# Two experts' inputs weighed ahead of the state loop and six inside it, and a gate moved to VectorE

## The diff under test

For the last batch, `weigh` is called for experts 0 and 1 in the prologue, and for experts 2 to 7 in the state loop, in every second step, behind GpSimd's product with B. The product of y and the gate of the batch before goes from GpSimd to VectorE and stands later in the order. `sres` goes: x1 gets a buffer for each batch, and the normalized form enters the experts' sum as a product with the identity on TensorE. In `TAIL`, the step `xpad` goes ahead of `g_second` and `gexp`, `taps_1` ahead of `weights`, and `z` and `ztanh` ahead of `taps_2`.

```diff
-B_PROLOGUE = (("xn2T", "sres"), ("zn",), ("znT", "gates"), ...
+B_PROLOGUE = (("xn2T",), ("zn",), ("znT", "gates"), ...
...
 TAIL = ("w2", "w1", "w1", "xn2T", "s2_16", "zn", "gates", "g_copy", "s2_17", "b_epi0", "si", "znT",
-        "si", "g_first", "b_epi1", "xmT", "xi", "mg", "g_second", "gexp", "xpad", "w1", "sres", "weights", "w_rows", "taps_1",
-        "wT", "ztanh", "taps_2", "w2", "z", "w3", "w1", "mg", "sz", "taps_3", "w3", "conv_tanh", "w2", "si", "w2", "si", "xs",
-        "mg", "dt", "xp", "dt_abs", "w3", "mg", "w3", "dt_exp", "dt_log", "b_out", "delta", "u")
+        "si", "g_first", "xmT", "xi", "mg", "xpad", "g_second", "b_epi1", "taps_1", "gexp", "w1", "weights", "wT", "w_rows", "z", "ztanh",
+        "taps_2", "w2", "w3", "mg", "sz", "taps_3", "w3", "w1", "conv_tanh", "w2", "si", "w2", "si", "xs", "mg",
+        "dt", "xp", "dt_abs", "w3", "mg", "w3", "dt_exp", "dt_log", "b_out", "delta", "u")
...
-        x1 = sb("x1", [P, NT, DM])
+        x1 = [sb(f"x1_{a}", [P, NT, DM]) for a in range(NB)]
...
-        sres = sb("sres", [P, NT, DM])
...
# GpSimd
-            def gate_y(b):
-                pool.wait_ge(y_added.sem, y_added.now(b, NS))
-                pool.wait_ge(y_summed.sem, y_summed.now(b, NS))
-                pool.tensor_tensor(flat(yz), flat(y), flat(sz), ALU.mult).then_inc(yz_ready.sem, 1)
...
-                    elif kind == "b_epi1":
-                        gate_y(b - 1)
-                    elif kind == "b_pro" and n == "sres":
-                        pool.wait_ge(xn2_ready.sem, xn2_ready.now(b, 1))
-                        pool.tensor_tensor(sum_of(b)[:], x1[:], xn2[:], ALU.add).then_inc(sres_ready.sem, 1)
...
                     elif kind == "b_pro" and n == "taps_2" and b == LAST:
-                        for e in range(NE):
+                        for e in range(2):
                             weigh(e, b)
                     elif kind == "s2" and n <= NS:
                         if n >= 1:
                             add_y(n - 1, b)
                         if n + 1 < NS and b == LAST:
                             times_B(n + 1, b)
+                        if b == LAST and n % 2 == 0 and n // 2 + 2 < NE:
+                            weigh(n // 2 + 2, b)
...
# TensorE, in m2 and in late_w3
+                    if b == LAST and k == 0:
+                        pe.matmul(YB[:], ident[:], xn2T[b][:], start=False, stop=False)
...
# VectorE
+            def gate_y(b):
+                dve.wait_ge(y_added.sem, y_added.now(b, NS))
+                dve.wait_ge(y_summed.sem, y_summed.now(b, NS))
+                dve.tensor_tensor(flat(yz), flat(y), flat(sz), ALU.mult).then_inc(yz_ready.sem, 1)
...
             def b_experts(b):
                 dve.wait_ge(experts_turned, 1)
-                dve.wait_ge(sres_ready.sem, sres_ready.now(b, 1))
-                dve.tensor_tensor(sres_all, E_tail[:], sres_all, ALU.add).then_inc(experts_added, 1)
+                dve.tensor_tensor(x1_all, E_tail[:], x1_all, ALU.add).then_inc(experts_added, 1)
```

More of the change, by code:

```diff
@@ L53 @@
 GATES_PER_STEP = 4
-B_PROLOGUE = (("xn2T", "sres"), ("zn",), ("znT", "gates"), ("xmT", "g_copy"), ("xi", "g_first"), ("xpad", "g_second"),
+B_PROLOGUE = (("xn2T",), ("zn",), ("znT", "gates"), ("xmT", "g_copy"), ("xi", "g_first"), ("xpad", "g_second"),
         ("taps_1", "gexp", "z"), ("taps_2", "ztanh"), ("taps_3",), ("conv_tanh", "weights", "sz"), (), ("xs",), ("dt", "xp"),
@@ L347, in program @@
         zn_ready = Sem("zn_ready", 1)
-        sres_ready = Sem("sres_ready", 1)
         h1_full = Sem("h1_full", len(h1_uses))
@@ L498, in program @@
         Y_tail = H2
-        sum_of = lambda b: x1 if b == LAST else sres
         E_tail, O_tail = YB, (*LG, *TP)
@@ L1255, in m2 @@
                     pe.matmul(YB[:], W3T[:, k // 2, k % 2, :], m_g[:, k % 2, :], start=(k == 0), stop=False)
+                    if k == 0:
+                        pe.matmul(YB[:], ident[:], xn2T[b][:], start=False, stop=False)
             def late_w2(j):
@@ L1547, in a_epi2 @@
                 dve.wait_ge(xres_ready.sem, xres_ready.now(a, 1))
-                if a:
-                    dve.wait_ge(sres_ready.sem, sres_ready.before(a))
-                dve.tensor_tensor(x1.rearrange("p t d -> p (t d)"), tp_bank("x1", a)[:], xres.rearrange("p t d -> p (t d)"),
+                dve.tensor_tensor(x1[a].rearrange("p t d -> p (t d)"), tp_bank("x1", a)[:], xres.rearrange("p t d -> p (t d)"),
                                   ALU.add).then_inc(tp_sem("x1", a), 1)
@@ L1585, in x1_stats @@
                 dve.wait_ge(tp_sem("x1", b), tp_done("x1", b))
-                stats(x1, stat_b, mom_b, var_sb_b, c, var_b)
+                stats(x1[b], stat_b, mom_b, var_sb_b, c, var_b)
             def x1_norm(b):
                 dve.wait_ge(rstd_b.sem, rstd_b.now(b, 1))
-                norm(xn2, x1, mom_b, rstd_sb_b, xn2_ready)
+                norm(xn2, x1[b], mom_b, rstd_sb_b, xn2_ready)
             def b_pro(n, b, c):
@@ L1738, in b_epi3 @@
                     dve.wait_ge(out_stored.sem, out_stored.before(b))
-                dve.wait_ge(sres_ready.sem, sres_ready.now(b, 1))
-                dve.tensor_tensor(xo.rearrange("p t d -> p (t d)"), E_tail[:], sres.rearrange("p t d -> p (t d)"),
+                dve.tensor_tensor(xo.rearrange("p t d -> p (t d)"), E_tail[:], x1[b].rearrange("p t d -> p (t d)"),
                                   ALU.add).then_inc(out_ready.sem, 1)
@@ L1762, in b_store @@
                     dve.wait_ge(out_product, t + 1)
-                    dve.tensor_tensor(xo[:, t, :], O_tail[t][:, 0:P], sum_of(b)[:, t, :], ALU.add).then_inc(out_ready.sem, 1)
-            sres_all = sum_of(LAST).rearrange("p t d -> p (t d)")
+                    dve.tensor_tensor(xo[:, t, :], O_tail[t][:, 0:P], x1[b][:, t, :], ALU.add).then_inc(out_ready.sem, 1)
+            x1_all = x1[LAST].rearrange("p t d -> p (t d)")
             first = []
@@ L1827, in walk @@
                         s2(n, b - 1)
+                    elif kind == "b_epi1":
+                        gate_y(b - 1)
                     elif kind == "b_epi2":
```

## The program it belongs to

```python
x = x1
xn = _layernorm(x)
x = x + ssm(xn) + experts(xn)

# ssm: (returns out + residual, the residual being xn)
y = scan(dA, dBx, C) + xs * D          # h = dA * h + dBx, y = sum over states of h * C
y = y * silu(z)
out = y @ out_w.T + xn

# experts:
for e in range(8):
    w_e = sum(probs * (top_i == e))
    g = silu(xn @ W1[e].T) * (xn @ W2[e].T)
    out = out + (g @ W3[e].T) * w_e[..., None]
```

## Where the time went without the edit

| What | us |
| --- | --- |
| Time, median of 3 runs (lowest to highest) | 438.04 (437.48 to 438.55) |
| The profiled execution: time | 437.83 |
| The profiled execution: span of the slowest core | 436.0 |
| VectorE busy in the span | 356.1 |
| TensorE busy (products) | 328.9 |
| ScalarE busy | 217.6 |
| GpSimd busy | 177.6 |

### One profiled run, no edit

How to read it: one execution, slowest core, us unless ns; L and a number is a source line. 1 busy time by engine, 2 the same in 40 slices (tenths; PEclk the granted TensorE clock), 3 DMA queues, 4 the chain that set the end, 5 groups by cost and what they waited for, 6 DMA issues and landing times.

```text
span 436.0 us, 3819 instructions; the slowest of 8 cores (432.6 to 436.0 us)
## 1 busy us (share of the span) xinstructions
PE 328.9 (75%) x1131; PEld 183.7 (42%) x1131; DVE 356.1 (82%) x537; ACT 217.6 (50%) x402; POOL 177.6 (41%) x131
## 2 busy tenths in 40 slices
PE   0888899888979869787898878913268647788776
PEld 0655566455457445444554443410223222233234
DVE  2399256867166777999998999999888899999996
ACT  1367667577238668663865666311035433433430
POOL 2038221488022014364221322251330967677771
PEclk9999999999969969996999999868569969999999
DMA  7900000000000000532534456522006375445200
GB/s 208 315 1 3 24 0 2 0 2 1 0 2 2 0 0 9 106 110 49 83 81 78 82 62 98 110 59 48 0 2 149 107 185 150 115 102 124 65 1 25
DMA packets 14661, 27.88 MB, mean 64 GB/s; under 512 B 1824, under 2 KB 3168, under 8 KB 14256
## 3 DMA queue, kind: packets, MB, share of 16 engines
q1 hardware_dynamic: 13584, 26.96, 27.0%
q10 hardware_dynamic: 1056, 0.67, 0.5%
HBM read 26.94 MB, written 0.69 MB: 63 GB/s over the span
## 4 chain that ended last, share of the span: by engine, by line
DVE 39%; PE 27%; issue 16%; POOL 7%; ACT 5%; DMA 5%; DVEq 0%; SPq 0%; POOLq 0%; ACTq 0%
DVE hst L1715 12%; PE bank L1154 6%; DVE hst L1726 4%; PE bank L1077 4%; PE bank L1069 3%; PE bank L1071 3%; PE bank L1070 3%; DVE m_g L1672 3%; POOL xs L677 3%; DMA BCs<-rows 3%; DVE xs L1707 2%; DVE neg_max L1522 2%; DMA VO<-in_attn_o 2%; PE bank L1116 2%; DVE hst L1576 1%
## 5 line engine op out<-in xcount | busy, mean ns | idle before, releaser
L677 POOL TENSOR_TENSOR xs<-xs,hst 128x512 f32<-128x512 f32 x32 | 41.7, 1302 | 105.8 <-DVE hst L1726 105.8
L1154 PE MATMUL bank<-PT,VO 128*128 128x512 f32 x128 | 66.6, 610 | 2.5 <-ACT PT L792 2.5
L1522 DVE TENSOR_REDUCE neg_max<-bank 128x1 f32<-128x512 f32 x64 | 43.8, 685 | 19.8 <-PE bank L1071 19.1
L840 ACT ACTIVATE Pb<-bank,neg_max 128x512 f32<-128x512 f32 x64 | 44.3, 691 | 29.5 <-DVE neg_max L1522 29.5
L665 POOL TENSOR_TENSOR Pb<-Pb,rsum 128x512 f32<-128x512 f32 x22 | 27.8, 1266 | 59.2 <-DVE rsum L1527 59.2
L1077 PE MATMUL bank<-ident,Pb 128*128 128x128 f32 x256 | 39.9, 279 | 15.1 <-DVE GT_lo L1488 12.0
L1069 PE MATMUL bank<-xnT_hi,GT_hi 128*128 128x512 f32 x64 | 43.9, 686 | 4.7 <-ACT Pb L840 3.1
L1077 PEld LDWEIGHTS bank<-ident,Pb 128*128 128x128 f32 x256 | 31.9, 145 | 33.3 <-issue 26.3
L1715 DVE TENSOR_TENSOR_SCAN hst<-dA,dBx 128x1024 f32<-128x1024 f32 x16 | 42.1, 2631 | 0.0
L792 ACT ACTIVATE PT<-bank 128x512 f32<-128x512 f32 x64 | 38.1, 596 | 5.5 <-PE bank L1077 5.3
L1715 DVE TENSOR_TENSOR_SCAN hst<-bank,dBx 128x1024 f32<-128x1024 f32 x16 | 36.4, 2277 | 0.0
(11 more groups left out here) (236 smaller groups left out, 723.6 us busy)
## 6 DMA issues: line engine op xcount, KB each, us to landing
BCs<-rows SPq DMA_DIRECT2D x26, 512.0 KB, 6.3
Pb<-rows SPq DMA_DIRECT2D x6, 512.0 KB, 5.1
wB<-rows SPq DMA_DIRECT2D x8, 256.0 KB, 5.0
PT<-rows SPq DMA_DIRECT2D x8, 256.0 KB, 6.7
W1T<-in_W SPq DMA_DIRECT2D x1, 1024.0 KB, 8.9
W2T<-in_W SPq DMA_DIRECT2D x1, 1024.0 KB, 12.0
W3T<-in_W SPq DMA_DIRECT2D x1, 1024.0 KB, 14.0
VO<-in_attn_q SPq DMA_DIRECT2D x1, 576.0 KB, 6.7
```

Of the source, the lines that this page charges most:

```text
L677: pool.tensor_tensor(y[:, 1, :], y[:, 1, :], hst[:, k % 2, 1, :], ALU.add).then_inc(y_added.sem, 1)
L840: act.activation(Pb[:, p % 4, :], lg_bank(f"s{p}", a)[:], ACT.Exp, bias=neg_max[:, p % 4:p % 4 + 1], accum_out=psum_row[:, p % 4:p % 4 + 1 ...
L1154: ins = pe.matmul(YA[:], VO[:, m, h * P:(h + 1) * P], PT[:, h % 2, m, :], start=(h == 0 and m == 0), stop=(h == NH - 1 and m == NT - 1))
L1522: dve.tensor_reduce(neg_max[:, s % 4:s % 4 + 1], lg_bank(f"s{s}", a)[:], AX.X, ALU.max, negate=True).then_inc(max_ready.sem, 1)
```

## A guess before measuring

VectorE was taken to set the pace in the last batch. With 5 us lost in the loop, 3 won in the prologue and the turn at zero, about 2 us slower: 439.8 us, range 437.0 to 442.2.

## Measured

The edit cost 2.4% of the run time.

| What | Before, us | After, us |
| --- | --- | --- |
| Time, median (lowest to highest) | 437.92 (437.48 to 438.55) | 448.42 (447.69 to 456.45) |
| The profiled execution: time | 437.83 | 447.69 |
| The profiled execution: span of the core on the page | 436.0 | 445.3 |
| VectorE busy in the span | 356.1 | 357.9 |
| TensorE busy (products) | 328.9 | 336.7 |

The change makes the kernel slower: the ratio is 1.0236, with a 95% interval of 1.0216 to 1.0255, some 10.5 us. The experiments ran on two chips on which in nearly every execution some cores, of the kernel before too (452.23 us on both), took some 15 us more at a lower TensorE clock; in the traces these cores are late at x1 already, and from x1 on their stretches are like those of the other cores, so I compare the kernels from that point, as means of the eight cores of each profiled execution.

What follows compares the result with a forecast made beforehand.

Steps and rivals of the forecast that it cites:

- The turn counts as zero: Turn from batch to batch: gate's move to VectorE (1.2 us) and later weights and z, against two stalls gone, net zero.
- the stalls that go: Turn: two VectorE stalls leave with GpSimd's gate; a 128x32 product took 1.22 us under it, otherwise 0.2.
- 4 us are given back in the prologue: Prologue of the last batch: VectorE regains 4 us as six weighings leave; second scan some 3 us earlier.
- 5 us lost in the loop: State loop: each weighing slows VectorE's product with C by 0.8 to 0.9 us, 5 us lost in all.
- The rival, that the load quickens once GpSimd is quiet and the loop loses little: Load of B and C quickens, weighing costs the loop only 0.3 us a product: 435.5 us; chance of faster 0.22.

## Looking back

### Why the prediction missed

The forecast was 439.8 us with a range of 437.0 to 442.2, slower by 2 us; it is slower by 10.5. Its direction held, its size did not.

**The main cause of the loss.** It has two parts. The new order of the turn from one batch to the next delays xs, the convolution's result, by 5.4 us and, behind it, the load of the rows of B and C; and weighing six experts in the state loop lengthens the loop by 6.3 us. All sums here run from VectorE's add that writes x1 to the last scan of the last batch, as means of the eight cores. With the old order alone put back, the sum fell from 130.4 to 123.2 us (120.2 before the change); with all eight products put back ahead of the loop alone, to 123.8 us; with both, to 118.6 us.

Counted from that last kernel, the order alone costs 5.2 us (123.8 less 118.6), the weighing alone 4.7 us (123.2 less 118.6), and both 11.8 us. The 1.9 us above their sum come from the start of the loop. With the old order, moving the six products into the loop lets the first scan start 2.6 us earlier; with the new order it starts 0.7 us later, as the rows are late and the quicker chain to u gains nothing. Of these 3.3 us the loop gives 1.4 back. The rest of the change, the gate on VectorE and the sum on TensorE, costs nothing: with both parts undone the sum is 1.6 us below the kernel before, and the time 0.9957 of its time (0.991 to 1.0003).

**"The turn counts as zero": wrong, and the step that failed.** The prediction saw that the experts' weights now come after the first taps of the convolution, and with them z (the product for the block's gate), and set that against the stalls that go. It priced neither what stands behind z nor TensorE's clock. The order list moves `z` not only ahead of `taps_2` but also ahead of `w2`, the expert's product for which VectorE waits (`ztanh` stood ahead of `taps_2` before as well). So in TensorE's program this product stands behind z, z behind the copy of the weights, and the weights behind the taps. On core 3, the slowest, TensorE idled 2.88 us for the weights; its granted clock had reached full and was back at half when z came, so that z and the expert's product took 1.9 to 2.1 us each and not 1.0 to 1.1. VectorE stood 5.66 us for the expert's product, and did not wait for it before. On four of the eight cores the clock was at half again for the products behind xs, which put the load off by another 0.8 us on the mean. With the weights alone put ahead of the taps, xs came 2.0 us earlier; with the expert's product alone ahead of z, 2.6 us; with both, 4.5 us; with the whole old order, 6.3 us. What the last 1.8 us are made of was not separated.

**"4 us are given back in the prologue", of which some 3 us were to reach the second scan: right in size, and worth nothing in this kernel.** With six of the eight weighings gone from beside it, the chain from xs to u needs 11.6 us, before 15.9. The load of the rows was expected to hardly move. It moves with xs, from which its rows are made: xs came 5.4 us later, VectorE's first product with B had to wait about 3 us (mean of the cores) for the first rows, and it started 4.1 us later than before. With the old order put back the start came near the forecast: against the kernel with both parts undone, the first scan started 2.6 us earlier (44.9 and 47.5). The loop behind it did not.

**"5 us lost in the loop": 6.3 us, and by another way, so that the nearness is luck.** Expected was that the weighing slows the product with C beside it, by 0.8 to 0.9 us a product. In the trace that product keeps its 1.31 us and the weighing waits for it; the delay goes down GpSimd's queue to its product with B, whose end then falls on the next product with C, which takes 2.33 us. That costs 1.0 us. The first weighing of the loop cost nothing on core 3 (it took 1.26 us and started 1.0 us ahead of the product with C), so five products cost 5.1 us there; on cores where VectorE's first rows came early and GpSimd's late, the first steps were slow as well, which makes 6.3 us on the mean. With the old order put back GpSimd could start its first product with B only 3.7 us after VectorE's, the first two steps took 5.9 and 5.8 us where they take 4.7 with both parts undone, and the loop lost 7.3 us. So there too, with the turn as before, moving the six products cost 4.7 us and not 2: this term was sized too small. The first step's slowness is not the weighing's alone: with all eight products ahead of the loop and the new order, three of eight cores had a first step of 5.6 to 5.9 us.

The Trainium skill, page "SBUF — State Buffer", section "SBUF: two separate sides", says that VectorE, with two inputs in SBUF, and a GpSimd operation that reads SBUF take their shared ports as an exclusive lock for a whole instruction, and that "the other fully blocks". The trace agrees: 1.14 us of the weighing's 2.25 lie behind the end of VectorE's product, and 1.08 us of VectorE's 2.33 behind the end of GpSimd's.

**The rival, that the load quickens once GpSimd is quiet and the loop loses little,** did not come about. The first rows were there 14.7 us after xs (mean of the cores; before, they were there by 16.0 us at the latest, when VectorE's first product with B began without a wait). Counted from the end of the products that the rows are made of, the changed kernel had them after 10.0 us on the mean (7.3 to 11.6); with all eight weighings put back ahead of the loop, the four cores that waited for them had them after 9.4 to 10.8 us. So a quieter GpSimd shows no quicker load. And the loop lost 1.0 us a product.

### What to carry to other kernels

An engine's idle time is free only if nothing that it does there holds what a busier engine needs: GpSimd had 1.16 us idle in each step, and a product of 1.26 us in every second step made that step's successor 1.0 us longer. When a list orders the work of all engines, price a swap on each engine in turn: what now stands in front of the product that someone waits for, and whether the gap that arises lets TensorE's clock fall. And before counting a gain, look what else must arrive at the same place; here it was a load that starts from the very result that the reordering made late.

### What was not expected of the hardware

The weight of a gap on TensorE's clock differed between kernels, and between cores of one execution, with nearly the same gap. With the weights alone put ahead of the taps, an idle stretch of 1.65 us followed by 0.60 us of work and 0.73 us of idling ended at half clock (1.71 and 1.92 us for the products of z; granted clock 1.00 from 324 to 326 us and 0.59 in the next 2 us). With the expert's product put ahead of z as well, the same 1.65 us followed by 0.60 and 1.02 us of work did not (1.12 us; granted clock 1.00). On another core of that execution, after 2.49 us idle with the same work behind it, the clock was at half for the next products (1.01 us for the turn and 1.91 us; granted clock 0.50 from 323 to 325 us) and full again for the second product of z (1.02 us).

A product of GpSimd that was blocked showed as a longer product (2.25 us and not 1.26) and not as idle time, and so did VectorE's (2.33 us and not 1.31): a row's length holds its wait for the other engine.
